# Late slots in another order and down parts one chunk later in a routed-experts and quantised feed-forward kernel

## The chip, the cores and the metric

The kernel runs on one core of one Trainium2 chip. The metric is the device time of one execution in microseconds, the median of three runs. The engines are TensorE (PE, with its weight loads as PEld), VectorE (DVE), ScalarE (ACT), GpSimd (POOL) and SyncE (SP), each with an instruction queue of its own. They wait for one another by semaphores.

## The reference

```python
x = x + xattn(layernorm(x), token_ids, ctx, ctx, ctx)      # (4, 512, 512)
# xattn: e = min(clip(id, 0, 24999) // 6250, 3); with the matrix W = ctx[e]:
#        y = (silu(n @ W.T) * (n @ W.T)) @ W.T
x = x + ffn(layernorm(x), w_gate, w_up, w_down, ln_weight)
# ffn:   h = silu(bit_linear(n, w_gate)) * bit_linear(n, w_up)   # 512 -> 2048
#        h = ln_weight * h * rsqrt(mean(h * h) + 1e-6)
#        out = bit_linear(h, w_down)                             # 2048 -> 512
# bit_linear(a, w): a rounded to 8 bits by its row's largest value,
#                   w to -1, 0, 1 by its mean absolute value, then a @ w.T
```

There are 2048 tokens of 512 features, four experts of one 512 x 512 matrix each, and weights of 2048 x 512, 2048 x 512 and 512 x 2048.

## The kernel before

All data stays on the chip between the two parts. The tokens are sorted by expert and gathered in tiles of 128. Three tiles hold a border between two experts, and each is worked on twice: so there are 19 slots (NS = 19), the first three with the extra copies, the others with tiles 0 to 15. The extra results are kept in `y_extra` and added to their tile by three merges. The code has no scheduler. What each engine does, and in which order, is written out in one block per engine, and only semaphores tie the blocks together.

**Expert part, one pass of the loop over t for a slot.** VectorE takes statistics of slot t+3 (slot_stats, L1269 to L1277). GpSimd makes the two scalars of it (slot_r, L479 and L482). ScalarE normalises the rows (slot_xn, L682). TensorE transposes them (slot_xt, L938). ScalarE takes the high halves (slot_xh, L674) and VectorE the low halves (slot_xl, L1283). TensorE multiplies by the expert's matrix in 12 matmuls (slot_z, L956). ScalarE and VectorE form silu(z) z (slot_silu L657, slot_h L1312). TensorE transposes it (slot_ht, L949), the halves are taken again (slot_hh L690, slot_hl L1289), TensorE multiplies again (slot_y, L956), and VectorE adds the result to the tile (slot_add, L1298). A merge (L1329) stands at t = 7, 8 and 9. Beside this run the absolute sums of the feed-forward weights (ScalarE, L790), their means (a matmul with 4 columns, L928, and L1577 to L1581 on VectorE) and their rounding to -1, 0, 1 on GpSimd (L588, L594), whose results SyncE transposes by DMA (L399). keep_warm (L905) is a run of matmuls at the start whose result nobody reads. The experts' matrices are transposed in 16 groups. Their low halves are group_lo(0) to group_lo(15) on VectorE (L1262).

**Feed-forward part, step u.** In step u the engines work on gate and up of tile u, on the rounding of tile u-1's hidden values, and on down of earlier tiles. A tile has four chunks c of 512 hidden features. TensorE makes gate_up(u, c), 8 matmuls (L1016), and after it four of the 16 matmuls of a down (L1083). In before these are down(u-3, part 3) behind gate_up(u, 0) and down(u-2, parts 0, 1, 2) behind gate_up(u, 1), (u, 2), (u, 3). ScalarE takes silu (L757) and VectorE multiplies (hidden, L1471). GpSimd multiplies by ln_weight (weigh, L547). ScalarE sums squares of each half of a tile's hidden values (square, L766): the second half of tile u-1 stands in its queue ahead of silu(u, 0). VectorE finds the largest value (hidden_max, L1478) and the factor (hidden_both L1523, L1528, L1535). ScalarE rounds to integers (tile_qi, L774), VectorE casts them (hidden_q, L1542), and SyncE transposes them by DMA (L418) for down. VectorE adds the down result to the tile (result, L1550) and GpSimd scatters the rows (L574). The input of tile u+1 or u+2 is prepared in the same step: statistics (tile_stats L1420, tile_mean L1427), centring (tile_xc, L742), largest value (tile_max L1443, tile_inv, tile_factor L1453), rounding (tile_xi, L749), cast (tile_qx, L1461) and a transposing DMA (L408). GpSimd makes its scalars (x_scalars L528, x_steps L536 and L539) between weigh(u, 2) and weigh(u, 3), and silu(u+1, 0) waits for them. Tile 0 to 2 are prepared inside the last slots (t = 13 to 18).

Step u's instruction order on VectorE in before, from the middle of a step on, is hidden(u,1), result(u-3), hidden_q(u-1), hidden(u,2), tile_max, tile_inv, hidden(u,3), hidden_max, tile_factor. Then follow those of the next step: hidden(u+1,0), tile_stats, hidden_max, tile_mean, tile_qx, hidden_both, three small ones, and hidden(u+1,1).

Of the kernel before, what the change touches and what calls it, by code (L numbers as in the profile page):

```python
# [26 lines left out]
def routed_experts_then_quantised_ffn(  # L27
# [21 lines left out]
    NX = E - 1  # L49
    NS = NX + NT  # L50
# [12 lines left out]
    with ctx:  # L63
# [301 lines left out]
        def live(u):  # L365

            return 0 <= u < NT
# [264 lines left out]
        def _(act):  # L632
# [169 lines left out]
            for t in range(4, NS):  # L802
# [7 lines left out]
                if u in (0, 1):  # L810
                    tile_xc(u, u)
# [11 lines left out]
                if t + 3 < NS:  # L823
                    slot_xn(t + 3)
                if u in (0, 1):
                    tile_xi(u, u)
# [33 lines left out]
        def _(pe):  # L860
# [60 lines left out]
            keep_warm(10)  # L921
# [176 lines left out]
            def step(u, par):  # L1098
                if live(u):
                    gate_up(u, par, 0)  # L1100
                if live(u - 3):
                    down(u - 3, 1 - par, NC - 1)
                if u == NT + 1:
                    for c in range(NC):
                        last_transposes(c)
                for c in range(1, NC):
                    if live(u):
                        gate_up(u, par, c)
                    if live(u - 2):
                        down(u - 2, par, c - 1)  # L1110
# [11 lines left out]
        def _(dve):  # L1122
# [192 lines left out]
            def merge(b, t):  # L1315
# [8 lines left out]
                dve.wait_ge(ln_bn, t + 3)  # L1324
                dve.wait_ge(xn_ok, t + 3)
                dve.wait_ge(added, t - 2)
# [74 lines left out]
            group_lo(14)  # L1401
            slot_stats(4)
            group_lo(15)
# [148 lines left out]

            for t in range(4, NS):
# [4 lines left out]
                if u == 2:  # L1558
                    tile_qx(0, 0)
# [4 lines left out]
                if MERGE <= t < MERGE + NX:  # L1564
                    merge(t - MERGE, t)
                if t + 3 < NS:
                    slot_stats(t + 3)
# [30 lines left out]
                if u in (0, 1):  # L1598

                    dve.wait_ge(added, NX + u + 1)  # L1600
                if u in (0, 1):
                    tile_stats(u, u)
                    tile_mean(u, u)
                    tile_var(u, u)

            def step(u, par):
# [28 lines left out]
                if live(u):  # L1635
                    hidden(u, par, 1)
                if live(u - 3):
                    result(u - 3, 1 - par)
# [3 lines left out]
                elif live(u - 1) and u not in CHAIN_FIRST:  # L1642
                    hidden_q(u - 1, 1 - par)
                if live(u):
                    hidden(u, par, 2)
# [48 lines left out]
```

## Time and profile before

| what | value |
|---|---|
| median of 3 runs | 323.32 us (322.91 to 324.89) |
| time of the profiled execution | 324.73 us |
| its span | 323.0 us |
| granted TensorE clock, mean | 0.991 of full speed |
| PE busy | 303.4 us, 94% |
| DVE busy | 247.0 us, 76% |
| ACT busy | 215.1 us, 67% |
| POOL busy | 230.8 us, 71% |
| time until PE's first matmul | 5.0 us |

The busy times are of the profiled execution, whose time is 1.4 us above the median and 1.7 above its span. A matmul's duration of 379 ns is longer than the distance from one start to the next, since matmuls are pipelined, so TensorE's pace is read from the distance between starts. The other engines' times of one instruction overlap by less than 0.1 us.

### The profile page before, as it was taken

The numbers are of one execution on the slowest core, as the hardware profiler recorded it, in microseconds if no ns is written. First come the engines' busy times: TensorE is split into PE (matmuls) and PEld (weight loads), VectorE is DVE, ScalarE is ACT, GpSimd is POOL, SyncE is SP. The second block draws the span as 40 slices with busy tenths as digits, with TensorE's granted clock in tenths as the row PEclk, the third lists the DMA queues.
The fourth block names the chain that finished last, engine by engine and source line by source line (L and its number), as shares of the span: only waits on it lengthen the run. The fifth ranks groups of instructions, "written<-read, shape, count | busy, mean of one in ns | idle before, by whom it ended". The sixth has DMA issues, their size and how long they took to land.

```text
span 323.0 us, 5656 instructions
## 1 busy us (share of the span) xinstructions
PE 303.4 (94%) x1505; PEld 151.0 (47%) x1505; DVE 247.0 (76%) x565; ACT 215.1 (67%) x305; POOL 230.8 (71%) x298
## 2 busy tenths in 40 slices
PE   1799999999999998999999999999999999999993
PEld 1555645554555554544443444344444444444441
DVE  5798977657874689638868898989889898986591
ACT  3787578768666754345757877787777867787530
POOL 2354776247587676993479799997999979999554
PEclk9979999999999999999999999999999999999998
DMA  6989689206999396543223433534244433444303
GB/s 205 351 307 374 184 288 383 94 0 155 241 209 244 65 121 183 107 81 68 55 43 67 82 84 80 115 84 89 64 109 98 84 79 84 109 80 105 89 12 131
DMA packets 75615, 43.64 MB, mean 135 GB/s; under 512 B 66048, under 2 KB 66048, under 8 KB 75456
## 3 DMA queue, kind: packets, MB, share of 16 engines
q1 hardware_dynamic: 72784, 34.09, 44.4%
q0 software_dynamic: 2800, 9.18, 8.0%
q8 instruction: 14, 0.23, 0.3%
q14 instruction: 17, 0.14, 0.1%
HBM read 22.81 MB, written 4.19 MB: 84 GB/s over the span
## 4 chain that ended last, share of the span: by engine, by line
PE 35%; DVE 20%; issue 17%; ACT 13%; POOL 8%; DMA 4%; DVEq 1%; POOLq 0%; SPq 0%; ACTq 0%
PE psum L956 25%; ACT STAGE L774 6%; DVE STAGE L1471 5%; POOL STAGE L547 4%; DMA STAGE<-experts_dram 3%; DVE stb L1420 3%; ACT STAGE L757 2%; PE psum L1016 2%; PE psum L938 2%; PE psum L949 2%; DMA CT<-STAGE 2%; ACT w_junk L766 2%; DVE sx L1443 2%; POOL out_dram L574 2%; PE psum L905 1%
## 5 line engine op out<-in xcount | busy, mean ns | idle before, releaser
L1016 PE MATMUL psum<-WT,STAGE 128*128 128x512 bf16 x512 | 120.3, 379 | 0.1
L547 POOL TENSOR_TENSOR STAGE<-STAGE 128x512 f32<-128x512 f32 x64 | 81.4, 1273 | 22.8 <-DVE STAGE L1471 22.0
L1016 PEld LDWEIGHTS psum<-WT,STAGE 128*128 128x128 bf16 x512 | 49.8, 98 | 60.8 <-DMA STAGE<-STAGE 0.6
L1083 PE MATMUL psum<-WT,CT 128*128 128x512 bf16 x256 | 64.6, 379 | 1.4 <-DMA CT<-STAGE 1.4
L1471 DVE SCALAR_TENSOR_TENSOR STAGE<-psum,sx,STAGE 128x512 f32<-128x512 f32 x64 | 47.6, 747 | 9.4 <-ACT STAGE L757 8.4
L956 PE MATMUL psum<-CT,xT 128*128 x228 | 52.5, 379 | 0.9 <-DVE CT L1262 0.6
L956 PE MATMUL psum<-CT,hT 128*128 x228 | 52.3, 379 | 0.6 <-issue 0.6
L757 ACT ACTIVATE STAGE<-psum,sx 128x512 f32<-128x512 f32 x64 | 43.1, 676 | 9.9 <-PE psum L1016 7.1
L774 ACT ACTIVATE STAGE<-STAGE,sh 128x2048 int16<-128x2048 f32 x15 | 30.0, 2002 | 27.7 <-DVE sh L1535 27.7
L1083 PEld LDWEIGHTS psum<-WT,CT 128*128 128x128 bf16 x256 | 24.7, 98 | 32.3 <-DMA CT<-STAGE 3.0
L1478 DVE TENSOR_REDUCE sh<-STAGE 128x1 f32<-128x1024 f32 x31 | 37.4, 1206 | 1.8 <-POOL STAGE L547 1.8
L766 ACT ACTIVATE w_junk<-STAGE 128x1024 bf16<-128x1024 f32 x32 | 33.7, 1052 | 5.3 <-DVE STAGE L1471 4.6
L479 POOL TENSOR_TENSOR rx<-ve,half_neg 128x1 f32<-128x1 f32 x19 | 10.6, 559 | 32.5 <-DVE ve L1277 32.4
L956 PEld LDWEIGHTS psum<-CT,hT 128*128 128x128 f16 x228 | 22.3, 98 | 24.5 <-issue 1.4
L956 PEld LDWEIGHTS psum<-CT,xT 128*128 128x128 f16 x228 | 22.2, 98 | 24.4 <-issue 2.2
L1312 DVE SCALAR_TENSOR_TENSOR h_a<-psum,h_scale,g_a 128x512 f32<-128x512 f32 x16 | 12.0, 750 | 25.2 <-ACT g_a L657 23.6
L588 POOL TENSOR_SCALAR STAGE<-STAGE,wscale 128x2048 int32<-128x2048 f32 x12 | 23.8, 1980 | 1.9 <-DVE wscale L1581 1.9
L594 POOL TENSOR_SCALAR w_tern<-STAGE 128x2048 bf16<-128x2048 int32 x12 | 22.7, 1894 | 1.0
L690 ACT ACTIVATE hT<-psum 128x512 f16<-128x512 f32 x19 | 11.3, 597 | 18.0 <-PE psum L949 18.0
L790 ACT ACTIVATE w_junk<-STAGE 128x2048 bf16<-128x2048 f32 x12 | 22.9, 1907 | 0.0
L1542 DVE CAST STAGE<-STAGE 128x2048 bf16<-128x2048 int16 x15 | 10.5, 699 | 13.1 <-ACT STAGE L774 13.1
L657 ACT ACTIVATE g_a<-psum,z_scale 128x512 f32<-128x512 f32 x16 | 11.0, 686 | 14.1 <-PE psum L956 13.9
(164 smaller groups left out, 422.4 us busy)
## 6 DMA issues: line engine op xcount, KB each, us to landing
STAGE<-w_gate_dram SPq DMA_DIRECT2D x8, 512.0 KB, 9.0
STAGE<-w_up_dram SPq DMA_DIRECT2D x8, 512.0 KB, 7.3
STAGE<-w_down_dram SPq DMA_DIRECT2D x8, 512.0 KB, 5.1
STAGE<-experts_dram SPq DMA_DIRECT2D x3, 1024.0 KB, 8.5
STAGE<-experts_dram SPq DMA_DIRECT2D x2, 512.0 KB, 9.7
STAGE<-ln_weight_dram SPq DMA_DIRECT2D x1, 1024.0 KB, 6.0
X<-x_dram,idx POOLq DMA_INDIRECT x16, 6.5
STAGE<-STAGE SPq DMA_TRANSPOSE x16, 2.4
```

What stands on the lines that cost most here:

```text
L547: nc.gpsimd.tensor_tensor(hw[par][:, c * D:(c + 1) * D], h[:, c * D:(c + 1) * D], lnw[:, c * D:(c + 1) * D], ALU.mult).then_inc(hw_ok, 1)
L588: nc.gpsimd.tensor_scalar(w_chunk(c).bitcast(I32), w_chunk(c), col(wscale, c // WN), 0.0, ALU.mult, ALU.add).then_inc(w_int, 1)
L594: nc.gpsimd.tensor_scalar(w_tern[c % 2][:, :], w_chunk(c).bitcast(I32), 1.0, -1.0, ALU.min, ALU.max).then_inc(w_q, 1)
L757: nc.scalar.activation(g_b[n % RING], gate_ps[pair(n)], ACT.Silu, scale=sx[:, par, 6:7]).then_inc(gs_ok, 1)
L766: nc.scalar.activation(junk, h[:, half * F // 2:(half + 1) * F // 2], ACT.Square, scale=float(F) ** -0.5 / ROOT_SCALE, accum_out=sh[:, par ...
L774: nc.scalar.activation(qi, hw[par], ACT.Copy, scale=sh[:, par, 12:13]).then_inc(qi_ok, 1)
L790: nc.scalar.activation(w_junk[:, :], w_chunk(c), ACT.Abs, accum_out=col(wsum, c)).then_inc(w_abs, 1)
L956: done_by = nc.tensor.matmul(ps, rows[:, part * KC + k, :], CT[:, bass.ds(off + (cpart * KC + k) * D, D)], start=(part == 0 and cpart == 0 ...
L1016: done_by = nc.tensor.matmul(ps[pair(n)].rearrange("p (c i) -> p c i", i=P), qxT[par][:, k, :], block_w[:, k, :, :], start=(k == 0), stop= ...
L1083: done_by = nc.tensor.matmul(d_ps[par].rearrange("p (c i) -> p c i", i=P), qT[par][:, k, :], rows_w[:, k, :, :], start=(k == 0), stop=(k = ...
L1471: nc.vector.scalar_tensor_tensor(h[:, c * D:(c + 1) * D], up_ps[pair(n)], sx[:, par, 7:8], g_b[n % RING], ALU.mult, ALU.mult).then_inc(hb_ ...
L1478: nc.vector.tensor_reduce(sh[:, par, 5 + half:6 + half], hw[par][:, half * F // 2:(half + 1) * F // 2], AXX, ALU.max, apply_absolute_value ...
```

## The change

On VectorE:
- in the loop over the slots a merge stands behind slot_hl instead of ahead of slot_stats; its three waits ask for one slot more;
- at t = 14 (u = 1) the cast tile_qx(0) stands at the slot's end, where the statistics of tile 1 were; at t = 15 (u = 2) slot_stats(18) and then the statistics of tile 1 stand right behind slot_h;
- group_lo(15) stands ahead of slot_stats(4);
- in the feed-forward steps result(u-3) stands behind hidden(u, 2) instead of behind hidden(u, 1), and so hidden_q(u-1) stands right behind hidden(u, 1).

On ScalarE tile_xc(1) stands behind slot_xn(18). On TensorE keep_warm has 7 matmuls instead of 10 the third time, and each down part stands one gate_up chunk later: parts 2 and 3 of tile u-3 behind gate_up(u, 0) and (u, 1), parts 0 and 1 of tile u-2 behind gate_up(u, 2) and (u, 3). GpSimd and SyncE keep their order.

```diff
@@ scalar
-                if u in (0, 1):
-                    tile_xc(u, u)
+                if u == 0:
+                    tile_xc(0, 0)
...
                 if t + 3 < NS:
                     slot_xn(t + 3)
+                if u == 1:
+                    tile_xc(1, 1)
@@ tensor
-            keep_warm(10)
+            keep_warm(7)
...
-                if live(u):
-                    gate_up(u, par, 0)
-                if live(u - 3):
-                    down(u - 3, 1 - par, NC - 1)
+                for c in range(2):
+                    if live(u):
+                        gate_up(u, par, c)
+                    if live(u - 3):
+                        down(u - 3, 1 - par, c + 2)
...
-                for c in range(1, NC):
+                for c in range(2, NC):
                     if live(u):
                         gate_up(u, par, c)
                     if live(u - 2):
-                        down(u - 2, par, c - 1)
+                        down(u - 2, par, c - 2)
@@ vector
-                dve.wait_ge(ln_bn, t + 3)
-                dve.wait_ge(xn_ok, t + 3)
-                dve.wait_ge(added, t - 2)
+                dve.wait_ge(ln_bn, t + 4)
+                dve.wait_ge(xn_ok, t + 4)
+                dve.wait_ge(added, t - 1)
...
+            group_lo(15)
             slot_stats(4)
-            group_lo(15)
...
                 slot_h(t)
                 if u == 2:
-                    tile_qx(0, 0)
+                    slot_stats(NS - 1)
+                    tile_first(1)
...
-                if MERGE <= t < MERGE + NX:
-                    merge(t - MERGE, t)
...
                 slot_hl(t)
-                if u in (0, 1):
-                    dve.wait_ge(added, NX + u + 1)
-                if u in (0, 1):
-                    tile_stats(u, u)
-                    tile_mean(u, u)
-                    tile_var(u, u)
+                if MERGE <= t < MERGE + NX:
+                    merge(t - MERGE, t)
+                if u == 0:
+                    tile_first(0)
+                if u == 1:
+                    tile_qx(0, 0)
...
                     hidden(u, par, 1)
+                if live(u - 1) and not last(u - 1) and u not in CHAIN_FIRST:
+                    hidden_q(u - 1, 1 - par)
+                if live(u):
+                    hidden(u, par, 2)
                 if live(u - 3):
                     result(u - 3, 1 - par)
...
-                elif live(u - 1) and u not in CHAIN_FIRST:
-                    hidden_q(u - 1, 1 - par)
-                if live(u):
-                    hidden(u, par, 2)
```

tile_first(u) is the wait for the tile's addition, then tile_stats, tile_mean and tile_var.

VectorE in a feed-forward step, before, from hidden(u, 1) (L1471) over result (L1550), hidden_q (L1542) and tile_max (L1443) to hidden(u, 3):

```order
L1471 SCALAR_TENSOR_TENSOR STAGE<-psum,sx,STAGE 128x512
L1550 SCALAR_TENSOR_TENSOR CT<-psum,sh,X1 128x512
L1542 CAST STAGE<-STAGE 128x2048
L1471 SCALAR_TENSOR_TENSOR STAGE<-psum,sx,STAGE 128x512
L1443 TENSOR_REDUCE sx<-STAGE 128x1
L1447 RECIPROCAL sx<-sx 128x1
L1471 SCALAR_TENSOR_TENSOR STAGE<-psum,sx,STAGE 128x512
```

The same place with the change, where the line numbers are three higher (L1474 is hidden, L1553 result, L1545 hidden_q):

```order
L1474 SCALAR_TENSOR_TENSOR STAGE<-psum,sx,STAGE 128x512
L1545 CAST STAGE<-STAGE 128x2048
L1474 SCALAR_TENSOR_TENSOR STAGE<-psum,sx,STAGE 128x512
L1553 SCALAR_TENSOR_TENSOR CT<-psum,sh,X1 128x512
L1446 TENSOR_REDUCE sx<-STAGE 128x1
L1450 RECIPROCAL sx<-sx 128x1
L1474 SCALAR_TENSOR_TENSOR STAGE<-psum,sx,STAGE 128x512
```

The result instruction has moved from ahead of the cast to behind the hidden product that follows the cast, ahead of tile_max and hidden(u, 3).

VectorE from slot_hl(14) (L1289) to slot_add (L1298) of the next slot in before; L1420 to L1435 are tile 1's statistics, L1312 is slot_h(15), L1461 tile_qx(0), L1283 slot_xl(17) and L1269 to L1277 slot_stats(18):

```order
L1289 TENSOR_TENSOR hT0<-psum,hT0 128x512
L1420 BN_STATS stb<-X1 128x6
L1427 BN_AGGR mvb<-stb 128x2
L1434 TENSOR_SCALAR sx<-mvb 128x1
L1435 TENSOR_SCALAR sx<-mvb 128x1
L1312 SCALAR_TENSOR_TENSOR h_a<-psum,h_scale,g_a 128x512
L1461 CAST STAGE<-STAGE 128x512
L1283 TENSOR_TENSOR xT1<-psum,xT1 128x512
L1269 BN_STATS st<-X1 128x6
L1273 BN_AGGR mv<-st 128x2
L1277 TENSOR_SCALAR ve<-mv 128x1
L1298 SCALAR_TENSOR_TENSOR X1<-psum,mask,X1 128x512
```

With the change (L1464 is the cast, L1272 to L1280 slot_stats(18), L1286 slot_xl(17)):

```order
L1292 TENSOR_TENSOR hT0<-psum,hT0 128x512
L1464 CAST STAGE<-STAGE 128x512
L1315 SCALAR_TENSOR_TENSOR h_a<-psum,h_scale,g_a 128x512
L1272 BN_STATS st<-X1 128x6
L1276 BN_AGGR mv<-st 128x2
L1280 TENSOR_SCALAR ve<-mv 128x1
L1423 BN_STATS stb<-X1 128x6
L1430 BN_AGGR mvb<-stb 128x2
L1437 TENSOR_SCALAR sx<-mvb 128x1
L1438 TENSOR_SCALAR sx<-mvb 128x1
L1286 TENSOR_TENSOR xT1<-psum,xT1 128x512
L1301 SCALAR_TENSOR_TENSOR X1<-psum,mask,X1 128x512
```

The cast stands ahead of slot_h, and the statistics of slot 18 right behind it, ahead of those of tile 1 and of the low half.

TensorE behind the last gate_up in before (L1083 is down, L1095 the transposes of tile 15's hidden values):

```order
L1016 MATMUL psum<-WT,STAGE 128x512 x8
L1083 MATMUL psum<-WT,CT 128x512 x4
L1016 MATMUL psum<-WT,STAGE 128x512 x8
L1083 MATMUL psum<-WT,CT 128x512 x24
L1095 MATMUL psum<-ident,STAGE 128x128 x16
L1083 MATMUL psum<-WT,CT 128x512 x16
```

With the change (L1018, L1085 and L1097 are the same three lines):

```order
L1018 MATMUL psum<-WT,STAGE 128x512 x8
L1085 MATMUL psum<-WT,CT 128x512 x4
L1018 MATMUL psum<-WT,STAGE 128x512 x8
L1085 MATMUL psum<-WT,CT 128x512 x28
L1097 MATMUL psum<-ident,STAGE 128x128 x16
L1085 MATMUL psum<-WT,CT 128x512 x16
```

Four more matmuls of down stand between the last gate_up and the transposes.

## Rows read from the trace of the kernel before

**Rows 1.** PE's timeline, feed-forward steps 7 and 14: start us, duration us, engine, instruction

```profile
213.42 1.89 PE L1016 MATMUL psum<-WT,STAGE 128*128 128x512 bf16 x8
...
285.94 1.89 PE L1016 MATMUL psum<-WT,STAGE 128*128 128x512 bf16 x8
```

**Rows 2.** PE's timeline at the start: in brackets idle before and who ended it

```profile
18.41 3.12 PE L905 MATMUL psum<-WT 128*128 128x512 f16 x10
...
30.99 0.66 PE L938 MATMUL psum<-ident,xn 128*128 128x128 f32 x4 [0.22 <-ACT xn L682]
...
44.25 2.76 PE L956 MATMUL psum<-CT,xT 128*128 x12 [0.56 <-DVE CT L1262]
```

**Rows 3.** PE's timeline, z of slots 8 and 11

```profile
75.10 2.75 PE L956 MATMUL psum<-CT,xT 128*128 x12
...
95.04 2.75 PE L956 MATMUL psum<-CT,xT 128*128 x12
```

**Rows 4.** Timeline of all engines around slots 16 to 18

```profile
123.70 1.90 POOL L594 TENSOR_SCALAR w_tern<-STAGE 128x2048 bf16<-128x2048 int32 x1
123.76 1.98 DVE L1461 CAST STAGE<-STAGE 128x512 bf16<-128x512 int16 x1
...
125.45 2.75 PE L956 MATMUL psum<-CT,xT 128*128 x12
...
127.43 0.55 POOL L479 TENSOR_TENSOR rx<-ve,half_neg 128x1 f32<-128x1 f32 x1 [1.83 <-DVE ve L1277]
...
129.24 0.65 PE L938 MATMUL psum<-ident,xn 128*128 128x128 f32 x4 [1.04 <-ACT xn L682]
```

**Rows 5.** Timeline of all engines in feed-forward steps 9 and 10

```profile
239.98 0.75 DVE L1471 SCALAR_TENSOR_TENSOR STAGE<-psum,sx,STAGE 128x512 f32<-128x512 f32 x1
240.05 2.00 ACT L774 ACTIVATE STAGE<-STAGE,sh 128x2048 int16<-128x2048 f32 x1 [1.57 <-DVE sh L1535]
240.65 0.74 DVE L1550 SCALAR_TENSOR_TENSOR CT<-psum,sh,X 128x512 f32<-128x512 f32 x1
...
242.09 0.70 DVE L1542 CAST STAGE<-STAGE 128x2048 bf16<-128x2048 int16 x1 [0.70 <-ACT STAGE L774]
...
244.25 0.75 DVE L1471 SCALAR_TENSOR_TENSOR STAGE<-psum,sx,STAGE 128x512 f32<-128x512 f32 x1
...
245.08 1.06 ACT L766 ACTIVATE w_junk<-STAGE 128x1024 bf16<-128x1024 f32 x1 [0.23 <-DVE STAGE L1471]
...
246.14 0.67 ACT L757 ACTIVATE STAGE<-psum,sx 128x512 f32<-128x512 f32 x1
...
249.32 0.26 DVE L1461 CAST STAGE<-STAGE 128x512 bf16<-128x512 int16 x1
...
249.52 2.64 POOL L547 TENSOR_TENSOR STAGE<-STAGE 128x512 f32<-128x512 f32 x2
...
250.13 2.00 ACT L774 ACTIVATE STAGE<-STAGE,sh 128x2048 int16<-128x2048 f32 x1 [1.28 <-DVE sh L1535]
```

**Rows 6.** Timeline of all engines, steps 3, 7, 13 and 15

```profile
176.48 1.27 POOL L547 TENSOR_TENSOR STAGE<-STAGE 128x512 f32<-128x512 f32 x1
...
177.53 0.37 DVE L1461 CAST STAGE<-STAGE 128x512 bf16<-128x512 int16 x1
...
178.45 2.00 ACT L774 ACTIVATE STAGE<-STAGE,sh 128x2048 int16<-128x2048 f32 x1 [2.24 <-DVE sh L1535]
...
218.20 1.22 DVE L1523 TENSOR_TENSOR sh<-sh 128x1 f32<-128x1 f32 x1
...
281.51 2.00 ACT L774 ACTIVATE STAGE<-STAGE,sh 128x2048 int16<-128x2048 f32 x1 [1.58 <-DVE sh L1535]
...
300.76 2.00 ACT L774 ACTIVATE STAGE<-STAGE,sh 128x2048 int16<-128x2048 f32 x1 [2.37 <-DVE sh L1535]
```

**Rows 7.** The page's costliest groups: busy us, mean ns, idle before and releaser

```profile
L1083 PE MATMUL psum<-WT,CT 128*128 128x512 bf16 x256 | 64.6, 379 | 1.4 <-DMA CT<-STAGE 1.4
```

**Rows 8.** PE's timeline, the last transposes

```profile
311.96 1.97 PE L1095 MATMUL psum<-ident,STAGE 128*128 128x128 f32 x16 [0.49 <-DVE STAGE L1506]
```

More of the change, by code:

```diff
@@ L1551, in result, with tile_first @@
                                                ALU.mult, ALU.add).then_inc(res_ok, 1)
+            def tile_first(u):
+                dve.wait_ge(added, NX + u + 1)
+                tile_stats(u, u)
+                tile_mean(u, u)
+                tile_var(u, u)
             for t in range(4, NS):
@@ L1563, in _ @@
                     tile_mean(2, 0)
-                if MERGE <= t < MERGE + NX:
-                    merge(t - MERGE, t)
-                if t + 3 < NS:
+                if t + 3 < NS and u != 2:
                     slot_stats(t + 3)
```

## The prediction

> **What bounds the kernel now.** I read the busy shares on the page first, then TensorE's timeline from end to end, then one step of the feed-forward part on the other engines. The reader is to see two regimes.
>
> Up to about 153 us TensorE goes from slot to slot with hardly a gap. What it waits for there is written before its rows: 0.56 us for the last low half of an expert's chunk, and 1.04 us for the normalised rows of slot 18 (L682) [rows 2, 4]. The three merges cost more than the waits show. From the z of slot 8 to that of slot 11 pass 95.04 - 75.10 = 19.94 us. The five slots from there to 125.45 take 30.41 us, or 6.08 each [rows 3, 4]. Three of these are 18.25, which leaves 1.7 us; as each stretch holds one pair of the short weight-mean matmuls, it is a little less, and I use 1.65 us for what the merges hold TensorE up.
>
> In the feed-forward part gate_up(u,0) starts at 213.42 for u = 7 and at 285.94 for u = 14: 10.36 us a step, without a gap [rows 1]. Beside it runs a loop over ScalarE, VectorE and GpSimd that could go faster: its quantising pass (tile_qi, L774) starts at 240.05 and again at 250.13, a period of 10.08 [rows 5]. Over the ten periods from step 3 to step 13 it takes 281.51 - 178.45 = 103.06, or 10.31 each, because now and then it falls behind and catches up [rows 6]. So the loop has 10.36 - 10.08 = 0.28 us of room per step and no more. That number decides this change.
>
> **The start.** Ten keep_warm matmuls take 3.12 us, seven of them 0.3 us each less; the last five of them already run at the faster rate, so three less give between 0 and 0.65 us. The chain into slot 2 is then fed by L682, for which TensorE waits 0.22 us anyway at 30.99 [rows 2]. I take 0.4, between the ends. group_lo(15) ahead of slot_stats(4) lets z of slot 3 start up to 0.56 us sooner, but slot_stats(4) comes 0.7 later, and ScalarE's x-hat of slot 4, its absolute sum and silu of slot 3 follow it without a gap, up to the transposes of slot 5. I take 0 (between 0 and 0.56 gained).
>
> **The merges.** They leave the place between the low half of x and the statistics, which feed L682 and by it TensorE's transposes. Behind slot_hl they have VectorE's idle time before slot_h of the next slot. The whole 1.65 us goes, if nothing new blocks them. They now wait for the rows of slot t + 3 to be normalised, which ScalarE does right behind the same slot_hh that slot_hl waits for; queued behind the merge is slot_h of the next slot, which is not ready by then. Bounds: 0 to 1.65 gained; I take 1.65.
>
> A merge reads two operands from SBUF, as L1523 does, and that one takes 1.22 us at 218.20 where it comes under GpSimd's L547 [rows 6]. In its new place the merge is released by the slot's last scalars, just when GpSimd turns to its quantising pass L588. The Trainium skill ("SBUF — State Buffer", Who interferes with whom) says that a VectorE instruction with two SBUF inputs and a GpSimd one that reads SBUF exclude each other, for the whole instruction and in order of issue. By this the merge waits out L588, which slot_h still hides; whether it waits out the ternary pass L594 as well is the third rival below, with its price. The trace agrees for L547 (1.22 us); no row has a merge under L588.
>
> **Slot 15.** tile_qx(0) waits 1.98 us for GpSimd's port (L594, 123.70 to 125.60), with the low half of slot 17 and the statistics of slot 18 behind it, and so the 1.04 us wait at 129.24. TensorE's slot ended at 125.45 + 2.59 = 128.04, so 1.20 us are lost [rows 4]. Now the cast stands ahead of slot_h, and the statistics of slot 18 right behind it. If the cast is blocked there, it is until L588 ends, before 123.70. Then slot_h, under a microsecond, and the statistics are done by 125.6, when L594 ends and GpSimd is free for the slot's scalars, which began at 127.43. The rows are ready 1.8 us sooner, at 129.24 - 1.8 = 127.4, ahead of 128.04. Gain 1.20 (bounds 0 and 1.20). ScalarE's tile_xc(1) goes behind slot_xn(18); tile_max(1) then waits for about as long as in before, and TensorE needs nothing of it for another slot.
>
> Sum before the feed-forward part: 0.4 + 1.65 + 1.20 = 3.25 us gained (0 to 4.1).
>
> **The feed-forward loop.** The down parts one chunk later give the transposed qh 2.6 us more; it was late by 1.4 us in two places [rows 7]. The tail gains the 0.49 us wait at 311.96, as four more matmuls fill it [rows 8]. Both only count while TensorE sets the pace. The price is on VectorE. Down of tile u-3 now ends behind gate_up(u,1), so result (L1550) has been put behind hidden(u,2). In before it sits at 240.65 between hidden(9,1) and the cast L1542, in a hole: VectorE then still idles 0.70 us for the end of L774 [rows 5]. Behind the cast there is no hole. Each later instruction up to hidden(9,3) moves by the start-to-start distance of such an instruction, 240.65 - 239.98 = 0.67 us. Followed through the rows:
> - hidden(9,3) 244.25 becomes 244.92; ScalarE's second square (L766), which waits 0.23 us for it at 245.08, starts at 245.75;
> - silu(10,0) started 1.06 after that square, 246.14, and now at 246.81. It is queued behind the square on ScalarE, so it can't pass;
> - hidden(10,0), statistics, hidden_max, mean hang on it, and the cast tile_qx (L1461), 249.32, is ready at 249.99.
>
> GpSimd does not move with them: its weigh(10,0) (L547) starts at 249.52, for it comes from hidden(9,2), the scalars and weigh(9,3), all behind the unmoved cast, and hidden(10,0) is done well before. Two of L547 take 2.64, so the first ends at 250.79 or so. In before the cast gets in 0.20 us ahead of it; now it comes 0.47 late. What that costs is in rows 6: a cast at 177.53 under an L547 that ends at 177.75 ends at 177.90, 0.15 after it, and L774 starts 0.55 later, at 178.45; and L1523 under another L547 takes 1.22 us. So here the cast ends at 250.79 + 0.15 = 250.94, L774 starts at 251.49, and the period is 251.49 - 240.05 = 11.44 us. The phase repeats: weigh(10,1) and all of GpSimd's work follow the new L774 as they did the old one, so every step loses. Bounds of a period: 10.08 (all hidden) and 10.08 + 0.67 + 1.27 = 12.0 (a whole L547); the row nearest, at 177.53, gives 11.44.
>
> result is live from step 3, so the ten periods from step 3 to step 13 take 114.4 instead of 103.06: 11.3 us. The last two (19.25 from 281.51 to 300.76) have no new tile to normalise and hang on GpSimd's scalars; 0.1 to 1.3 more, I take 0.2. The tail behind 300.76 hangs on the same chain and keeps its length. TensorE, whose steps need the transposed qx, then idles about 1.1 us a step.
>
> Sum: 11.3 + 0.2 - 3.25 = +8.2 us. Against the profiled execution's 324.73 us that is 332.9. That execution is 1.4 above the median of the three runs, 323.32, so the median to be measured is 323.32 + 8.2 = **331.5 us**, 2.5% slower. A measurement here can tell about 1% from no change.
>
> **Rivals.**
> - *TensorE keeps setting the pace* (faster). For it: VectorE still idles in every step, 0.70 us ahead of the cast alone, and its busy share is 76%. Against: the row at 245.08 shows ScalarE waiting for the very instruction that is moved. It decides if the loop's period stays under 10.36. Then TensorE gains 3.25, and of 1.4 + 0.49 = 1.9 in the last part some is given back, as gate_up(3,0) is reached one part (0.86 us) sooner than its operand; 1.5: 323.32 - 4.75 = 318.6 us.
> - *The shift without the collision.* The period is 10.08 + 0.67 = 10.75: 107.5 instead of 103.06, +4.4 + 0.2 - 3.25 = +1.4, 324.7 us. For it: GpSimd's L547 could also be late by 0.5 us. Against: none of its releasers moves.
> - *The moved merges wait out L588 and L594*, both near 2 us, hold up slot_h, and the 1.65 us is not gained: 333.2 us. For it: the 1.98 us at 123.76. Against: the cast at 177.53 got in as soon as one L547 ended. [...]
> - *The loop collides in other places as well* (a period of 12.0): 10 x 0.56 more, 337 us.
>
> **How the numbers follow.** Forecast 0.70, TensorE's pace 0.14, the shift alone 0.08, merges blocked 0.05, period 12.0 0.03. The forecast's own range is 329 to 334 (gain before 153 us between 2 and 4.1, the last two periods 0.1 to 1.3, a period 0.15 off). To leave out no more than 2 in 10, the whole range goes down to the shift alone: 324 to 334.5. Faster by over 1% is TensorE's pace, 0.13 (0.01 of it ends within 1%); within 1% 0.09 with the shift alone; slower by over 1% 0.78.
>
> **What would show it.** Right: L774 starts 11.4 us apart in steps 3 to 13; L1461 (now L1464) lasts over 0.9 us there instead of 0.26; result stands behind hidden(u,2); TensorE waits for the transposed qx once a step; z to z of slots 8 to 11 is 6.05 to 6.1; no wait for L682 at slot 18; the first gate_up of tile 1 about 3.25 us earlier than 153.49. Wrong: L774 10.1 or 10.4 us apart with short casts; L766's second square not waiting for hidden(u,3); TensorE without gaps after 155 us.

## The result and the profile after

The changed kernel takes 332.83 us (median of 4 runs, 332.32 to 334.24) against 323.72 us beside it: a ratio of 1.0278, 95% interval 1.025 to 1.0305. The profiled execution took 333.18 us, its span is 331.5. In the changed kernel TensorE's lines are L958 (z, y), L940 (x transposed), L951, L907 (keep_warm), L1018 (gate_up), L1085 (down) and L1097; VectorE's are L1265 (group_lo), L1286, L1332 (merge), L1464 (cast of qx), L1474 (hidden), L1526, L1538, L1545, L1553 (result). Lines of ScalarE, GpSimd and SyncE have kept their numbers.

The page of the changed kernel, the granted clock by slice and two of the costliest groups (busy us, mean ns, idle before and releaser):

```profile
PEclk9999999999999999999999999999999799999898
...
L1018 PE MATMUL psum<-WT,STAGE 128*128 128x512 bf16 x512 | 122.2, 384 | 10.3 <-DMA STAGE<-STAGE 6.2
...
L757 ACT ACTIVATE STAGE<-psum,sx 128x512 f32<-128x512 f32 x64 | 43.0, 677 | 6.9 <-POOL sx L539 2.9
```

TensorE's matmuls now wait 6.2 us for the transposed qx, which none did in before. ScalarE's silu waits 2.9 us in ten instances for L539, a scalar of GpSimd. That second row is the one the prediction did not expect.

TensorE's timeline before the feed-forward part: z of slots 3, 4, 8, 11 and 16, transposes for slots 5 and 18, gate_up of tile 1:

```profile
17.30 1.67 PE L907 MATMUL psum<-WT 128*128 128x512 f16 x7
...
42.76 2.75 PE L958 MATMUL psum<-CT,xT 128*128 x12
...
49.10 0.63 PE L940 MATMUL psum<-ident,xn 128*128 128x128 f32 x4 [0.33 <-DVE xT L1286]
...
50.15 2.76 PE L958 MATMUL psum<-CT,xT 128*128 x12
...
74.57 2.75 PE L958 MATMUL psum<-CT,xT 128*128 x12
...
92.86 2.75 PE L958 MATMUL psum<-CT,xT 128*128 x12
...
123.27 2.75 PE L958 MATMUL psum<-CT,xT 128*128 x12
125.86 0.60 PE L940 MATMUL psum<-ident,xn 128*128 128x128 f32 x4
...
150.06 10.20 PE L1018 MATMUL psum<-WT,STAGE 128*128 128x512 bf16 x46
```

Slot 8 to slot 11 takes 18.29 us, against 19.94 [rows 3]. The transposes of slot 18 follow z of slot 16 after 2.59 us without a wait [rows 4]. gate_up(1,0) starts at 150.06 instead of 153.49. Not all of these 3.43 us are the change's: about 0.8 of them is time that before's profiled execution lost at its start, as shown further down.

ScalarE's timeline of the changed kernel, tile_qi (L774) of steps 3, 8, 9, 13 and 15:

```profile
175.03 2.00 ACT L774 ACTIVATE STAGE<-STAGE,sh 128x2048 int16<-128x2048 f32 x1 [2.24 <-DVE sh L1538]
...
230.23 2.00 ACT L774 ACTIVATE STAGE<-STAGE,sh 128x2048 int16<-128x2048 f32 x1 [2.13 <-DVE sh L1538]
242.44 2.00 ACT L774 ACTIVATE STAGE<-STAGE,sh 128x2048 int16<-128x2048 f32 x1 [3.25 <-DVE sh L1538]
...
286.44 2.00 ACT L774 ACTIVATE STAGE<-STAGE,sh 128x2048 int16<-128x2048 f32 x1 [2.13 <-DVE sh L1538]
...
307.70 2.00 ACT L774 ACTIVATE STAGE<-STAGE,sh 128x2048 int16<-128x2048 f32 x1 [3.15 <-DVE sh L1538]
```

With these starts the 8.5 us between the spans can be laid out. "Before" is from [rows 6, 8] and from the first matmul of gate_up(1,0) at 153.49.

| stretch | before | after | difference | predicted |
|---|---|---|---|---|
| to gate_up(1,0) | 153.49 | 150.06 | -3.43 | -3.25 |
| from there to L774 of step 3 | 24.96 | 24.97 | 0 | 0 |
| ten periods, step 3 to 13 | 103.06 | 111.41 | +8.35 | +11.3 |
| last two periods | 19.25 | 21.26 | +2.01 | +0.2 |
| from there to the last transposes | 11.20 | 12.91 | +1.71 | 0 |
| from there to the end of the span | 11.04 | 10.89 | -0.15 | 0 |

The sum is near the forecast, the terms are not. Eight of the ten periods are 10.99 to 11.01 us, one is 11.19 and one, ending at 242.44, is 12.21. Here is one of the ordinary ones, on all engines of the changed kernel (rows of other work left out):

```profile
245.75 0.74 DVE L1553 SCALAR_TENSOR_TENSOR CT<-psum,sh,X 128x512 f32<-128x512 f32 x1
...
246.65 0.29 POOL L569 TENSOR_SCALAR sh<-sh,wq 128x1 f32<-128x1 f32 x1 [1.39 <-DVE CT L1553]
246.90 1.27 POOL L547 TENSOR_TENSOR STAGE<-STAGE 128x512 f32<-128x512 f32 x1
...
248.12 1.06 ACT L766 ACTIVATE w_junk<-STAGE 128x1024 bf16<-128x1024 f32 x1 [0.89 <-DVE STAGE L1474]
248.13 0.56 POOL L528 TENSOR_TENSOR sx<-sx,half_neg 128x1 f32<-128x1 f32 x1
...
249.08 0.31 POOL L539 TENSOR_SCALAR sx<-wq,sx 128x2 f32<-128x2 f32 x1
...
249.43 0.69 ACT L757 ACTIVATE STAGE<-psum,sx 128x512 f32<-128x512 f32 x1 [0.15 <-POOL sx L539]
...
252.62 0.26 DVE L1464 CAST STAGE<-STAGE 128x512 bf16<-128x512 int16 x1
...
252.89 1.26 POOL L547 TENSOR_TENSOR STAGE<-STAGE 128x512 f32<-128x512 f32 x1
...
253.43 2.01 ACT L774 ACTIVATE STAGE<-STAGE,sh 128x2048 int16<-128x2048 f32 x1 [2.13 <-DVE sh L1538]
```

Read it from the bottom. The cast L1464 takes 0.26 us: it stands clear of L547, which starts 0.27 later. So there is no collision, and the period is long all the same. silu(u+1,0), the row at 249.43, starts 6.99 us after the L774 at 242.44, where in before it was 246.14 - 240.05 = 6.09 [rows 5]. Two things are late for it, and each is measured from its L774. The square ahead of it in ScalarE's queue (248.12) waits 0.89 us for hidden(u,3) and starts at 5.68 us, against 245.08 - 240.05 = 5.03 in before: that is the shift of 0.67 which the prediction had, and in two experiments below it alone brings silu to 6.74. Then silu waits 0.15 us more for L539 of GpSimd, which came last. GpSimd is late because its multiply L569 waits 1.39 us for result (L1553) and weigh(u,2), the L547 at 246.90, is queued behind it. L569 writes the scalar that result(u-3) has read from the same place, so it needs result(u-3) done. In before result stood ahead of the cast and this wait was always over. The prediction took GpSimd as unmoved.

Three theories were set up. **G**: the delay passes from result over L569 and GpSimd to silu(u+1,0). **S**, the prediction's: it passes over hidden(u,3) and ScalarE's square L766, and the cast then collides with L547. **D**: the later down parts themselves cost the time.

### The profile page after: what moved, and what is told of

The parts are those of the page before. It is cut to its first block, busy times and chain, and to the rows that moved or that the text cites. A ratio compares the mean times of both kernels' runs of the same rounds, so it can differ in the third digit from the quotient of the medians.

```text
span 331.5 us, 5653 instructions
## 1 busy us (share of the span) xinstructions
PE 304.5 (92%) x1502; PEld 151.5 (46%) x1502; DVE 246.5 (74%) x565; ACT 215.2 (65%) x305; POOL 231.0 (70%) x298
## 4 chain that ended last, share of the span: by engine, by line
PE 35%; issue 17%; DVE 16%; POOL 14%; ACT 12%; DMA 3%; POOLq 1%; DVEq 1%; SPq 0%; ACTq 0%
PE psum L958 28%; POOL STAGE L547 7%; ACT STAGE L774 7%; ACT STAGE L757 3%; DVE CT L1553 3%; DMA STAGE<-experts_dram 3%; DVE stb L1423 2%; PE psum L940 2%; PE psum L951 2%; DVE STAGE L1474 2%; POOL sx L528 2%; PE psum L1018 2%; POOL out_dram L574 2%; ACT CT L641 1%; DVE CT L1265 1%
## 5 line engine op out<-in xcount | busy, mean ns | idle before, releaser
L1018 PE MATMUL psum<-WT,STAGE 128*128 128x512 bf16 x512 | 122.2, 384 | 10.3 <-DMA STAGE<-STAGE 6.2
L547 POOL TENSOR_TENSOR STAGE<-STAGE 128x512 f32<-128x512 f32 x64 | 81.2, 1270 | 18.9 <-DVE STAGE L1474 18.5
L1018 PEld LDWEIGHTS psum<-WT,STAGE 128*128 128x128 bf16 x512 | 49.7, 99 | 73.7 <-DMA STAGE<-STAGE 9.9
L1085 PE MATMUL psum<-WT,CT 128*128 128x512 bf16 x256 | 65.7, 386 | 0.0
L1474 DVE SCALAR_TENSOR_TENSOR STAGE<-psum,sx,STAGE 128x512 f32<-128x512 f32 x64 | 47.6, 748 | 11.8 <-ACT STAGE L757 11.0
L958 PE MATMUL psum<-CT,xT 128*128 x228 | 52.4, 379 | 0.6 <-ACT xT L674 0.4
L958 PE MATMUL psum<-CT,hT 128*128 x228 | 52.3, 379 | 0.1
L774 ACT ACTIVATE STAGE<-STAGE,sh 128x2048 int16<-128x2048 f32 x15 | 30.1, 2004 | 33.0 <-DVE sh L1538 33.0
L766 ACT ACTIVATE w_junk<-STAGE 128x1024 bf16<-128x1024 f32 x32 | 33.7, 1054 | 13.2 <-DVE STAGE L1474 12.7
L1085 PEld LDWEIGHTS psum<-WT,CT 128*128 128x128 bf16 x256 | 25.5, 100 | 31.3 <-issue 2.4
L1481 DVE TENSOR_REDUCE sh<-STAGE 128x1 f32<-128x1024 f32 x31 | 37.5, 1208 | 3.1 <-POOL STAGE L547 3.1
L958 PEld LDWEIGHTS psum<-CT,xT 128*128 128x128 f16 x228 | 22.3, 98 | 23.9 <-issue 2.2
L958 PEld LDWEIGHTS psum<-CT,hT 128*128 128x128 f16 x228 | 22.3, 99 | 23.6 <-issue 0.5
L1545 DVE CAST STAGE<-STAGE 128x2048 bf16<-128x2048 int16 x15 | 10.6, 708 | 20.7 <-ACT STAGE L774 20.7
L588 POOL TENSOR_SCALAR STAGE<-STAGE,wscale 128x2048 int32<-128x2048 f32 x12 | 23.7, 1977 | 1.9 <-DVE wscale L1590 1.9
L594 POOL TENSOR_SCALAR w_tern<-STAGE 128x2048 bf16<-128x2048 int32 x12 | 23.7, 1971 | 1.1
L690 ACT ACTIVATE hT<-psum 128x512 f16<-128x512 f32 x19 | 11.3, 596 | 16.2 <-PE psum L951 16.2
```

The source lines that it names most:

```text
L547: nc.gpsimd.tensor_tensor(hw[par][:, c * D:(c + 1) * D], h[:, c * D:(c + 1) * D], lnw[:, c * D:(c + 1) * D], ALU.mult).then_inc(hw_ok, 1)
L588: nc.gpsimd.tensor_scalar(w_chunk(c).bitcast(I32), w_chunk(c), col(wscale, c // WN), 0.0, ALU.mult, ALU.add).then_inc(w_int, 1)
L594: nc.gpsimd.tensor_scalar(w_tern[c % 2][:, :], w_chunk(c).bitcast(I32), 1.0, -1.0, ALU.min, ALU.max).then_inc(w_q, 1)
L766: nc.scalar.activation(junk, h[:, half * F // 2:(half + 1) * F // 2], ACT.Square, scale=float(F) ** -0.5 / ROOT_SCALE, accum_out=sh[:, par ...
L774: nc.scalar.activation(qi, hw[par], ACT.Copy, scale=sh[:, par, 12:13]).then_inc(qi_ok, 1)
L958: done_by = nc.tensor.matmul(ps, rows[:, part * KC + k, :], CT[:, bass.ds(off + (cpart * KC + k) * D, D)], start=(part == 0 and cpart == 0 ...
```

## The experiments

**One edit undone: result back in its old place.**

```
+                if live(u - 3):
+                    result(u - 3, 1 - par)
                 if live(u - 1) and not last(u - 1) and u not in CHAIN_FIRST:
                     hidden_q(u - 1, 1 - par)
                 if live(u):
                     hidden(u, par, 2)
-                if live(u - 3):
-                    result(u - 3, 1 - par)
```

> The changed kernel with one thing undone: on VectorE result(u-3) stands again right behind hidden(u,1), ahead of hidden_q and hidden(u,2); the down parts stay one chunk later, the late slots as changed. Theory G (the delay passes over GpSimd: result(u-3) releases its multiply L569, behind which weigh(u,2), the x scalars and so silu(u+1,0) stand): L569 has no wait, steps back at 10.1 to 10.4 us from square to square, time 323.7 - 3.4 = about 320.3 us. Theory D (the later down parts cost by themselves, since result must wait for them): result waits for TensorE by 0.3 us or more in each step, steps stay over 10.7, time 327 or more.

Measured: 320.98 us, ratio 0.9905 (0.9889 to 0.9922). Its ten periods take 278.78 - 176.47 = 102.31 us. The whole loss hangs on the place of result; D is out.

**That edit alone, on the kernel before.**

```
+                if live(u - 1) and not last(u - 1) and u not in CHAIN_FIRST:
+                    hidden_q(u - 1, 1 - par)
+                if live(u):
+                    hidden(u, par, 2)
                 if live(u - 3):
                     result(u - 3, 1 - par)
...
-                elif live(u - 1) and u not in CHAIN_FIRST:
-                    hidden_q(u - 1, 1 - par)
-                if live(u):
-                    hidden(u, par, 2)
```

> The kernel before with one edit: on VectorE hidden_q(u-1) and hidden(u,2) stand ahead of result(u-3); down parts and late slots as before. Theory G and the theory of the prediction (ScalarE's square behind hidden(u,3)) both put all of the loss on this edit: steps of 11.0 in place of 10.3, time 323.7 + 8.35 + 2.0 + 1.7 = about 335.8 us, a little less if the tail is the down parts' (334.1). Theory D: nearly nothing, 323.7 to 325.

Measured: 333.21 us, ratio 1.0281 (1.0264 to 1.0299). The loop repeats at 11.00 us from step 3 to step 13 (177.44 to 287.45), and the last two periods take 21.25. The expected 335.8 was too high, because the ten periods take 110.01 us and not 111.41 (the changed kernel's steps of 12.21 and 11.19 are absent here) and the tail 12.05 us from L774 to the transposes, 0.85 more than before and not 1.7.

**GpSimd's multiply moved out of the way.** L569 goes behind x_steps(u+1):

```
                 nc.gpsimd.tensor_scalar(s[:, 10:11], s[:, 7:8], s[:, 3:4], QMAX, ALU.mult, ALU.max).then_inc(p_a, 1)
+
+            def h_down(u, par):
+                s = sh[:, par, :]
                 pool.wait_ge(p_a, u + 1)
                 if past(u, 2):
                     pool.wait_ge(res_ok, u - 1)
...
                 if live(u + 1):
                     x_steps(u + 1, 1 - par)
+                if live(u - 1):
+                    h_down(u - 1, 1 - par)
                 if live(u):
                     weigh(u, par, 3)
```

> The changed kernel with one GpSimd instruction moved: the multiply L569 (which waits for result(u-3)) goes from its place ahead of weigh(u,2) to behind x_steps(u+1), ahead of weigh(u,3). Theory G: weigh(u,2) starts right behind hidden(u,2) again and the x scalars come in time; what binds next is ScalarE's square behind hidden(u,3), 0.67 us later than before: period 10.75, or 11.4 if the cast now falls on weigh(u+1,0) as the prediction had it; so 330 us without the collision, 337 with it. Theory S (ScalarE alone, GpSimd's wait costs nothing): period stays 11.0, 332.8 us.

Measured: 337.07 us, ratio 1.0397 (1.0373 to 1.0421), 4 us more than the changed kernel. Its timeline, all engines, one step. hidden is L1479 here, the square L771, silu L762, the cast L1469, tile_qi L779; the first row is tile_qi of this step, the last that of the next:

```profile
245.24 2.00 ACT L779 ACTIVATE STAGE<-STAGE,sh 128x2048 int16<-128x2048 f32 x1 [2.72 <-DVE sh L1543]
...
248.54 0.74 DVE L1558 SCALAR_TENSOR_TENSOR CT<-psum,sh,X 128x512 f32<-128x512 f32 x1
...
248.71 1.28 POOL L547 TENSOR_TENSOR STAGE<-STAGE 128x512 f32<-128x512 f32 x1 [0.65 <-DVE STAGE L1479]
...
250.92 1.06 ACT L771 ACTIVATE w_junk<-STAGE 128x1024 bf16<-128x1024 f32 x1 [0.89 <-DVE STAGE L1479]
...
251.98 0.67 ACT L762 ACTIVATE STAGE<-psum,sx 128x512 f32<-128x512 f32 x1
...
254.94 1.25 POOL L547 TENSOR_TENSOR STAGE<-STAGE 128x512 f32<-128x512 f32 x1
...
255.16 1.20 DVE L1469 CAST STAGE<-STAGE 128x512 bf16<-128x512 int16 x1
...
256.90 2.00 ACT L779 ACTIVATE STAGE<-STAGE,sh 128x2048 int16<-128x2048 f32 x1 [3.07 <-DVE sh L1543]
```

weigh(u,2) starts 3.47 us after tile_qi, as against 4.46 with L569 ahead of it, so GpSimd is in time. silu(u+1,0) now starts 6.74 us after tile_qi, straight behind the square: the prediction's 6.09 + 0.67 = 6.76. And the collision is there: the cast comes 0.22 us after the L547 of weigh(u+1,0) and lasts 1.20 us, and over its 16 instances the median is 1.19. The period is 11.66. So both ways exist. In the changed kernel GpSimd's scalar comes last and makes silu 0.25 us later than ScalarE's shift alone does (6.99 against 6.74); that is its own share of the 0.9 us a step. At the same time its wait keeps the cast clear of weigh(u+1,0), because it delays silu(u+1,0) and the cast less than it delays weigh(u+1,0): from silu(u+1,0) to that L547 pass 3.46 us with the wait and 2.96 without, to the cast 3.19 and 3.18.

**The same with a guard.** If that is so, a wait that holds weigh(u,0) back until hidden_both(u-1) is done must leave only the 0.67:

```
                 if live(u):
+                    if u >= 2:
+                        pool.wait_ge(v_m, u)
                     weigh(u, par, 0)
```

> The kernel with the multiply L569 moved behind x_steps, which took 337.1 us with steps of 11.66, and the same wait added: weigh(u,0) only after hidden_both(u-1). Theory of the prediction's two terms (0.67 on the way over ScalarE plus 0.9 to 1.0 for the cast that waits out weigh): only the 0.67 stays, steps of 10.75, 337.1 - 11 x 0.9 = about 327 us. Rival: the cast's lateness is no cause, or weigh, 0.6 us later, holds up what follows it: steps of 11.2 or more, 332 us or more.

Measured: 326.13 us, ratio 1.0093 (1.0057 to 1.0129), 11 us less than without the guard. Its timeline (hidden L1481, square L773, silu L764, cast L1471, tile_qi L781):

```profile
239.40 2.00 ACT L781 ACTIVATE STAGE<-STAGE,sh 128x2048 int16<-128x2048 f32 x1 [2.13 <-DVE sh L1545]
...
245.08 1.06 ACT L773 ACTIVATE w_junk<-STAGE 128x1024 bf16<-128x1024 f32 x1 [0.88 <-DVE STAGE L1481]
...
246.14 0.67 ACT L764 ACTIVATE STAGE<-psum,sx 128x512 f32<-128x512 f32 x1
...
249.31 0.26 DVE L1471 CAST STAGE<-STAGE 128x512 bf16<-128x512 int16 x1
...
249.72 2.50 POOL L547 TENSOR_TENSOR STAGE<-STAGE 128x512 f32<-128x512 f32 x2 [0.59 <-DVE sh L1533]
...
250.13 2.00 ACT L781 ACTIVATE STAGE<-STAGE,sh 128x2048 int16<-128x2048 f32 x1 [2.13 <-DVE sh L1545]
```

The period is 10.73, so GpSimd's own share of the changed kernel's 11.00 is 0.27. Both terms of theory S are thereby measured apart: 10.73 - 10.08 = 0.65 us for the shift, predicted 0.67, and 11.66 - 10.73 = 0.93 for the collision, predicted 11.44 - 10.75 = 0.69. The Trainium skill ("SBUF — State Buffer", Who interferes with whom) says that a copy or cast in a two-port mode (one that takes the SBUF ports shared with GpSimd) and a GpSimd instruction shut each other out, and that the order of issue decides which of them waits. The pair of kernels agrees: with the guard the cast goes first and takes 0.26 us, without it 1.20.

**The guard alone on the changed kernel** (the same two lines).

> The changed kernel with only that wait added (weigh(u,0) after hidden_both(u-1)); result(u-3) stays behind hidden(u,2) and L569 in its place. Here the delay comes over GpSimd, and only one step of 12.21 had hidden_both in weigh's shadow: that one falls to 11.0, the others stay: 332.8 - 1.2 = 331.6 us. If the cast's collision had a part in the other steps: 325 or less.

Measured: 331.34 us, ratio 1.0247 (1.0222 to 1.0272). The step of 12.21 becomes 11.08 and the others stay as they were, 11.00 but for one of 11.19. What that step was shows in the changed kernel's timeline: GpSimd's L547 and hidden_both (L1526), usually 0.15 us, began together (a near tie).

```profile
240.67 1.28 DVE L1526 TENSOR_TENSOR sh<-sh 128x1 f32<-128x1 f32 x1
240.68 1.26 POOL L547 TENSOR_TENSOR STAGE<-STAGE 128x512 f32<-128x512 f32 x1
```

| result(u-3) behind hidden(u,2) | without the guard | with the guard |
|---|---|---|
| L569 ahead of weigh(u,2) | 332.8 us, steps of 11.00 | 331.3 us, steps of 11.00 |
| L569 behind x_steps | 337.1 us, steps of 11.66 | 326.1 us, steps of 10.73 |

**The late slots alone.** This is the changed kernel with result back as in the first experiment and the down parts back:

```
-                for c in range(2):
-                    if live(u):
-                        gate_up(u, par, c)
-                    if live(u - 3):
-                        down(u - 3, 1 - par, c + 2)
+                if live(u):
+                    gate_up(u, par, 0)
+                if live(u - 3):
+                    down(u - 3, 1 - par, NC - 1)
...
-                for c in range(2, NC):
+                for c in range(1, NC):
                     if live(u):
                         gate_up(u, par, c)
                     if live(u - 2):
-                        down(u - 2, par, c - 2)
+                        down(u - 2, par, c - 1)
```

> The kernel before with only the change's edits ahead of the tile loop: merges at the end of slots 7 to 9, statistics of the last rows early, the cast of tile 0 at the end of slot 15, tile 1's centring later on ScalarE, 7 filling matmuls in place of 10, group_lo(15) earlier. Tile loop as before. If their gain of 3.4 us up to gate_up of tile 1 is kept to the end: 323.7 - 3.4 = 320.3 us, steps of 10.3 as before. Rival: the tile loop gives it back, since its rhythm is set by a chain that starts elsewhere: 323.7 us.

Measured: 321.95 us, ratio 0.9935 (0.9918 to 0.9951). The cast of tile 0 stands at the end of slot 14, as in the change. gate_up(1,0) starts at 150.22. Against before's profiled execution that is 3.3 us sooner; against three other kernels with before's code up to there (152.47 to 152.89) it is 2.3 to 2.7. Of that 2.1 us reach the end.

**The merges alone, and the order of slots 14 to 16 alone.**

The first, on the kernel before (the merge's three waits, which ask for one slot more, are left out here):

```
-                if MERGE <= t < MERGE + NX:
-                    merge(t - MERGE, t)
                 if t + 3 < NS:
...
                 slot_hl(t)
+                if MERGE <= t < MERGE + NX:
+                    merge(t - MERGE, t)
```

> The kernel before with only the three merges moved to the end of slots 7 to 9 (and their waits one slot later). The term of the prediction: z of slot 8 to z of slot 11 falls from 19.94 to 18.3 us, merges last 1.30 us behind L588 without a wait of TensorE for them; 323.8 - 1.65 = 322.2 us. Rival: the gain is lost by slot 18, where TensorE waits for normalised rows anyway, or in the tile loop by a near tie more: 323.8 us.

The second (parts of it; the rest is what the change does on VectorE and ScalarE in these slots):

```
                 if u == 2:
-                    tile_qx(0, 0)
+                    slot_stats(NS - 1)
+                    tile_first(1)
...
+                if u == 0:
+                    tile_first(0)
+                if u == 1:
+                    tile_qx(0, 0)
```

> The kernel before with only the order of slots 14 to 16 changed: statistics of the last rows and of tile 1 ahead in slot 15, the cast of tile 0 at the end of slot 14, tile 1's centring after slot 15's normalised rows. The term of the prediction: TensorE's wait for the rows of slot 18 (1.2 us) goes: 323.8 - 1.2 = 322.6 us, the cast lasts 1.7 us and delays nobody. Rival: the wait goes to the next transposes or the gain is lost in the tile loop: 323.8.

Measured: merges 323.12 us, ratio 0.9968 (0.9949 to 0.9987); slots 14 to 16 322.57 us, ratio 0.9953 (0.9938 to 0.9967). So the second gave the time that was expected (322.6), and the first, with 322.2 expected, was a miss: only 0.8 us of 1.65 reach the end, and its loop has two long steps, of 11.41 and 11.42 us. gate_up(1,0) starts at 151.23 and 151.51. The two experiments below, whose code up to there is that of before, start it at 152.60 and 152.89, and the one with only result moved at 152.47, not at 153.49. The terms by the middle of the first two, 152.75, are then 1.5 for the merges and 1.2 for slot 15. With both and the rest it is 150.06 to 150.22, so that nothing beyond the scatter of 0.4 is left for the start.

**The down parts alone, and the guard alone, on the kernel before.** The first is the edit of TensorE's step just shown, the other way round; the second the two lines of the guard.

> The kernel before with only TensorE's down parts one gate and up chunk later; VectorE's order and the late slots as before. From the two kernels with and without it (321.0 against 321.95 us): 323.0 us, steps unchanged at 10.1 to 10.4. Rival: that 1 us was one near tie less by chance, so 324.0; or the last tile pays for it at the end: 325.

> The kernel before with only the added wait on GpSimd (weigh(u,0) after hidden_both(u-1)). Before had two steps of 11.24 in place of 10.08, each with hidden_both of 1.22 us in weigh's shadow: both go, no step over 10.4, and TensorE runs at its own pace from gate_up(1,0) on: about 1.9 us less, 321.9. Rival: TensorE is the bound and these steps cost nothing: 323.8.

Measured: down parts 323.02 us, ratio 0.9979 (0.9969 to 0.9988), as expected. Guard 323.45 us, ratio 0.9978 (0.9963 to 0.9992), where 321.9 was expected: a miss. Its two long steps are gone, and from 217.97 to 280.13 the six periods are 10.36 each. These are the 10.36 of TensorE [rows 1]. From step 3 to step 13 it takes 102.57 us, before 103.06: there the periods of 10.08 between the long steps made good nearly all of them.

**The changed kernel with result back and the guard.**

> The changed kernel with result(u-3) back behind hidden(u,1), and one wait added on GpSimd: weigh(u,0) waits until hidden_both(u-1) of VectorE is done, so that neither the cast of tile u+1 nor hidden_both can stand in weigh's shadow. If a late cast is a near tie of two starts that cost 1.15 us once at 227 to 238 us, that step falls back to 10.1; TensorE waited only 1.0 us for it, so the time falls from 321.0 to about 320.0 us. Rival: TensorE is the bound and makes good the loss by itself, or the later weigh costs as much: 321.0.

Measured: 319.48 us, ratio 0.9873 (0.9852 to 0.9893), 1.3% less than before, the best of the series. TensorE's waits between 148 and 312 us, of this kernel:

```profile
PE psum L1020 <- DMA STAGE<-STAGE: 0.8, 1, 0.8
```

and of the one with result back and no guard:

```profile
PE psum L1018 <- DMA STAGE<-STAGE: 1.0, 1, 1.0
PE psum L1018 <- DVE STAGE L1474: 0.8, 1, 0.8
```

The columns are us in total, times and the longest. From gate_up(1,0) to the last transposes it takes 306.61 - 150.04 = 156.57 us, of which 0.8 is waiting. Without the guard the same stretch takes 309.40 - 151.53 = 157.87.

## Why the prediction came out as it did

The sign and the place were right. ScalarE's shift came as forecast, but GpSimd, which the prediction took as unmoved, came later still and by that kept the forecast collision away. So the size, 331.5 for a measured 332.83 us, is in part luck: ten periods too long by 2.95 us were made up by last periods and a tail too short by 1.81 and 1.71. Two of the signs named for a right forecast did not appear: L774 starts 11.0 and not 11.4 us apart, and the cast lasts 0.26 us and not over 0.9.

- **The merges (-1.65) and slot 15 (-1.20)**: both were gained up to gate_up(1,0). 1.65 between the z of slots 8 and 11, 1.5 by the experiment; 1.20 read in the trace and 1.2 by the experiment. In the changed kernel's timeline a merge (L1332) waits out L588 and not L594, so the third rival didn't occur:

```profile
75.35 1.98 POOL L588 TENSOR_SCALAR STAGE<-STAGE,wscale 128x2048 int32<-128x2048 f32 x1
...
76.56 1.30 DVE L1332 TENSOR_TENSOR X<-X,WT 128x512 f32 x1 [0.47 <-ACT xn L682]
...
77.41 2.20 POOL L594 TENSOR_SCALAR w_tern<-STAGE 128x2048 bf16<-128x2048 int32 x1
...
78.14 0.75 DVE L1315 SCALAR_TENSOR_TENSOR h_a<-psum,h_scale,g_a 128x512 f32<-128x512 f32 x1 [0.27 <-ACT g_a L657]
```

  L588 ends at 77.33 and the merge at 77.86; now L594 is the one that is held up, 2.20 us instead of 1.90 [rows 4], and slot_h waits for silu, not for the merge.
- **The start (-0.4)**: nothing. In the kernel with only the down parts moved, and ten filling matmuls, y of slot 1 starts at 39.71, in the changed one at 39.73. The 0.8 us by which before's profiled execution was later at 40.50 are its own: it was granted 0.83 of the full clock between 10 and 20 us. The term agreed with the trace by that chance. The z of slot 3 did come 0.7 sooner for group_lo(15), and the next transposes wait 0.33 for L1286; the z of slot 4 then starts at 50.15, no sooner than the 49.95 of the kernel with the down parts alone. Its 0 was right.
- **"GpSimd does not move with them"**: this step failed. The releasers of weigh(9,2), weigh(9,3) and the scalars were followed, but not that of L569, which stands ahead of them and waits for the very instruction that was moved. In before it showed no wait, so no row pointed to it; it stands in the code of h_steps. The second rival, a shift without collision, was turned down with the words "none of its releasers moves", for the same reason. What the runs show in its place: L569 waits 1.39 us, weigh(u,2) starts 4.46 us after tile_qi, and the period is 11.00.
- **Ten periods (+11.3)**: 8.35. The collision (0.69) did not come in the changed kernel and the shift on ScalarE (0.67) is the larger part of the 0.92 that a step got longer; GpSimd adds the last 0.27. Where GpSimd is in time both are there, 0.65 and 0.93 by the experiments, the second 0.24 larger than it was put. One near tie adds 1.2 in one step; the guard takes it away again. Before's ten periods hold two such steps, of 11.24 and 11.23.
- **Last two periods (+0.2)**: 2.01. With L569 out of the way they take 19.61, 0.36 more than before; ahead of weigh(u,2) it makes them 21.25. So this miss is the same step again.
- **The tail (0)**: 1.71, nearly all of it TensorE's clock, which the prediction left out. TensorE's timeline of the changed kernel at the end:

```profile
311.14 3.06 PE L1018 MATMUL psum<-WT,STAGE 128*128 128x512 bf16 x8 [4.02 <-DVE STAGE L1474]
314.00 6.77 PE L1085 MATMUL psum<-WT,CT 128*128 128x512 bf16 x28
320.61 1.91 PE L1097 MATMUL psum<-ident,STAGE 128*128 128x128 f32 x16
```

  The first row starts 3.44 us after L774, and in before 304.21 - 300.76 = 3.45, so the wait of 4.02 us adds nothing to the tail. Eight matmuls take 3.06 us and 1.89 elsewhere [rows 1], which is 1.2 of the 1.7. The 28 behind them take 6.77 us, and 6.21 in the kernel with result back and the guard, which is the other 0.6; the four added ones stand where TensorE waited 0.49 in before [rows 8]. The granted clock is 0.62 from 311 to 314 us and 0.81 from 314 to 317.
- **TensorE's waits (about 1.1 us a step)**: 6.2 us for the transposed qx in seven steps, the longest 2.2, and 4.0 for hidden(15,0) at the end. A loop at 11.00 leaves 0.64 a step over TensorE's 10.36 [rows 1]; the 1.1 belonged to 11.44.

The time gained before 150 us shows little in the comparison of the changed kernel with the one that has only result moved (332.83 and 333.21 us, each beside its own runs of before). In the traces gate_up(1,0) starts 152.47 - 150.06 = 2.41 us sooner in the changed kernel. Its lead at L774 is 2.41 us in step 3, 1.0 in steps 13 and 15 (1.2 went in the step of 12.21), and 0.14 at the last transposes (12.91 against 12.05 behind the last L774).

## What to carry to other kernels

When an instruction is moved, look up in the code every wait on the semaphore that it raises, on all engines, those included that never wait in the trace: a wait for a buffer or scalar to be free shows only once it is late. Then ask what stands in the queue behind each. Where a VectorE instruction of a kind that GpSimd was seen to hold up (here the cast, the merge and hidden_both) begins close to a GpSimd one (here 0.27 us ahead was free, 0.22 behind meant waiting for its end), their order is part of the schedule; one semaphore wait that fixes it was worth 11 us in one variant, 1.5 in two others and 0.5 in before, where TensorE sets the pace.

## What the runs showed of the hardware

The granted clock can fall behind a wait of TensorE, and the matmuls that follow then cost 1.7 us more, as in the tail above. The windows of three kernels around the last long wait: the changed one (wait of 4.02 us), the one with L569 moved (2.8 us), the same with the guard (2.85 us). Columns: busy us and instructions of PE, PEld, DVE, ACT, POOL, then the granted clock, DMA share, GB/s.

```profile
305.00:310.00 5.00, 2.12 (x10) 0.78 (x8) 2.03 (x5) 2.30 (x2) 2.00 (x4) 1.00 0.14 52
310.00:315.00 5.00, 3.86 (x11) 1.52 (x12) 4.37 (x7) 2.58 (x5) 3.74 (x5) 0.67 0.56 105
```

```profile
309.00:314.00 5.00, 3.10 (x15) 1.18 (x13) 2.11 (x5) 2.50 (x3) 1.95 (x3) 1.00 0.14 52
314.00:319.00 5.00, 4.06 (x11) 1.53 (x12) 4.36 (x7) 2.37 (x5) 4.03 (x5) 0.66 0.55 105
```

```profile
299.00:304.00 5.00, 3.52 (x17) 1.38 (x15) 1.80 (x5) 2.08 (x2) 2.24 (x4) 1.00 0.14 52
304.00:309.00 5.00, 3.63 (x17) 1.68 (x18) 4.31 (x6) 2.80 (x5) 3.56 (x4) 1.00 0.55 105
```

In the first two the mean of the 5 us behind the wait is 0.67 and 0.66, that is, 1.2 GHz for much of it; in the third it stays at 2.4 GHz after a wait as long as the second's. Why these two part was not tried. From L774 of step 15 to the transposes the second takes 12.91 us and the third 11.46.

The other surprise is the price of a near tie. An instruction on a single column (hidden_both, 0.15 us) took 1.28 us because GpSimd's 512-column multiply began within 0.01 us of it, and that moved all that followed by 1.2.
